# A decoder layer on one core: one projection each of K and Q with a shuffle on VectorE, x2 normalised by GpSimd, a mask by quarter-array products

**Profiler page.** How to read it: one execution, slowest core, us unless ns; L and a number is a source line. 1 busy time by engine, 2 the same in 40 slices (tenths; PEclk the granted TensorE clock), 3 DMA queues, 4 the chain that set the end, 5 groups by cost and what they waited for, 6 DMA issues and landing times. The chain is left out here.

```text
span 225.2 us, 6795 instructions
## 1 busy us (share of the span) xinstructions
PE 196.1 (87%) x2197; PEld 146.9 (65%) x2197; DVE 177.4 (79%) x579; ACT 115.8 (51%) x331; POOL 89.0 (40%) x161
## 2 busy tenths in 40 slices
PE   4978799999999999999999997987459999999920
PEld 1354476586686685685685774754229999999920
DVE  3236777888888888878999997889857999999950
ACT  2133553564654654554555653532046888888810
POOL 1024412522522522432423456655615155555551
PEclk9999999999999999999999999799755999999985
DMA  6632544534634666722212010010122133311000
GB/s 203 234 87 70 138 144 127 176 79 135 177 86 127 189 160 163 170 78 77 54 49 74 17 32 12 27 47 18 47 42 55 38 88 96 80 37 32 32 16 0
DMA packets 22594, 19.79 MB, mean 88 GB/s; under 512 B 6151, under 2 KB 17420, under 8 KB 22560
## 3 DMA queue, kind: packets, MB, share of 16 engines
q1 hardware_dynamic: 21024, 16.85, 27.9%
q0 software_dynamic: 1248, 2.12, 2.9%
q10 hardware_dynamic: 288, 0.39, 0.5%
HBM read 15.70 MB, written 4.10 MB: 88 GB/s over the span
## 5 line engine op out<-in xcount | busy, mean ns | idle before, releaser
L1189 POOL TENSOR_SCALAR ve<-mv 128x1 f32<-128x1 f32 x32 | 6.1, 191 | 70.8 <-DVE mv L853 42.3
L1255 POOL DMA_INDIRECT out<-res,xs x23 | 22.3, 970 | 23.6 <-DVE res L1168 22.1
L835 DVE TENSOR_REDUCE sc_max<-ps_sc 128x16 f32<-128x1024 f32 x16 | 19.5, 1222 | 12.8 <-PE ps_sc L432 12.8
L743 ACT ACTIVATE kbd<-qkt,cst 128x128 f32<-128x128 f32 x64 | 20.4, 390 | 10.6 <-POOL qkt L1237 10.6
L432 PE MATMUL ps_sc<-kbd,qkt 32*64 32x256 f32 x256 | 21.1, 398 | 5.2 <-ACT kbd L743 3.2
L645 PE MATMUL ps_sc<-w_sb,ht_sb 128*128 x184 | 24.8, 278 | 0.2 <-issue 0.2
L645 PEld LDWEIGHTS ps_sc<-w_sb,ht_sb 128*128 128x128 f32 x184 | 22.9, 196 | 0.4 <-issue 0.4
L707 ACT ACTIVATE p_sb<-s_sb,s_nmax 128x512 f32<-128x512 f32 x16 | 11.5, 720 | 22.4 <-DVE s_nmax L818 22.4
L699 ACT ACTIVATE pbt<-ps_bt 128x512 f32<-128x512 f32 x32 | 17.4, 595 | 10.9 <-PE ps_bt L469 10.9
L1248 POOL DMA_INDIRECT pages<-x,place_i x16 | 16.2, 1013 | 13.6 <-DVE place_i L1042 10.0
L512 PE MATMUL ps_s<-kt_sb,xt 128*128 128x512 f32 x32 | 19.3, 689 | 1.7 <-DMA xt<-in_x_t 1.7
(11 more groups left out here) (175 smaller groups left out, 471.7 us busy)
## 6 DMA issues: line engine op xcount, KB each, us to landing
x_and_scale<-in_x_and_scale SPq DMA_DIRECT2D x15, 320.0 KB, 3.4
near_sb<-in_w SPq DMA_DIRECT2D x8, 256.0 KB, 2.5
w_sb<-in_w SPq DMA_DIRECT2D x8, 256.0 KB, 3.9
pages<-blank SPq DMA_DIRECT2D x23, 65.0 KB, 3.7
xs<-pages SPq DMA_DIRECT2D x23, 65.0 KB, 1.9
xt<-in_x_t SPq DMA_DIRECT2D x16, 64.0 KB, 3.1
ct<-in_ctx_t SPq DMA_DIRECT2D x16, 64.0 KB, 1.9
mk<-in_mask SPq DMA_DIRECT2D x16, 32.0 KB, 1.9
```

What stands on the lines that cost most here:

```text
L743: mm = nc.scalar.activation(kbd[p.place][:, :, h, :], qkt[p.place][:, P:2 * P].rearrange("p (n k) -> p n k", n=2), ACT.Copy, scale=cst[:, ...
L835: nc.vector.tensor_reduce(sc_max[:, :], ps_sc[:, :].rearrange("p (h k) -> p h k", k=S), AX.X, ALU.max).then_inc(scmax_ready, 1)
L1255: pool.indirect_dma_start(out, bass.IndirectOffsetOnAxis(xs[done.index][:, D:D + 1].bitcast(U32), 0), res[done.place][:, :], None, bounds_ ...
```

**Old kernel.**

- median time: 227.4 us
- profiled execution: 227.02 us, span 225.2 us
- PE, DVE, ACT, POOL busy: 87%, 79%, 51%, 40% of the span
- granted TensorE clock, mean: 0.947 of full speed
- reduction of the scores (L835) starts, two slots in a row: 96.50 and 105.05 us
- x2 on VectorE (L871) in the slot between: 0.75 us, after 0.32 us of idle time
- in 90.00 to 98.50 us: PE, DVE, ACT, POOL busy: 8.35, 7.10, 4.60, 3.10 us, clock 1.00

**Reference program.**

```python
x = _layernorm(x + _L0_attn_ref(x, L0_attn_k, L0_attn_v, ...))
# cross-attention, _L0_xattn_ref(q=x, k=v=ctx_1024, mask, Wq, Wk, Wv, Wo, bo):
qh = (q @ Wq).reshape(B, S, NUM_HEADS, HEAD_DIM).transpose(0, 2, 1, 3)
kh = (k @ Wk).reshape(B, S, NUM_HEADS, HEAD_DIM).transpose(0, 2, 1, 3)
vh = (v @ Wv).reshape(B, S, NUM_HEADS, HEAD_DIM)
qh = _rope(qh)      # out_even = x1*cos - x2*sin, out_odd = x1*sin + x2*cos
kh = _rope(kh)
score = jnp.einsum('nhqd,nhkd->nhqk', qh, kh) / math.sqrt(HEAD_DIM)
score = jnp.where(mask == 0, jnp.float32(-10000.0), score)
attn = jax.nn.softmax(score, axis=-1)
out = jnp.einsum('nhqk,nkhd->nqhd', attn, vh).reshape(B, S, DIM) @ Wo + bo
x = _layernorm(x + out)
x = _layernorm(x + _L0_ffn_ref(x, ...))   # top-1 of 8 experts, 128 -> 512 -> 128
```

**Modification.**

- K and Q are projected once. VectorE's one product reads each of the two results twice, for cosine and sine, and a shuffle on VectorE then exchanges neighbouring partitions of the sine half; the sign of the sine moves with it. The weights lose 256 columns.
- The mask arrives with the two sequences' halves side by side in both orders (twice the bytes), and four products of 64 rows by 64 columns of the array put it into the accumulators, in place of two with the whole array.
- In slots with a stage `a`, x2 is normalised by POOL after its rope sum, where VectorE did it before; in the later slots VectorE still does it.
- In TensorE's slot the K projection moves ahead of the first half of the scores, and the transpose of x2 between the two halves.

```diff
...
@@ -531,22 +532,31 @@
                         pe.wait_ge(setup_done, SETUP)
                     pe.wait_ge(mb_ready, q.done)
                     wait_before(pe, sd_ready, q)
-                    for n in range(2):
-                        keep = mb[q.place][:, :].unsqueeze(1).to_broadcast([P, HEADS // 2, S])
-                        mm = nc.tensor.matmul(ps_sc[:, n * BANK:(n + 1) * BANK], ident_bf[:, :], keep, start=True,
-                                              stop=False)
+                    for far in range(2):
+                        for n in range(2):
+                            held = (n ^ far) * S
+                            keep = spread(mb[q.place][held:held + S, far * S:(far + 1) * S], 1, [S, HEADS // 2, S])
+                            mm = nc.tensor.matmul(ps_sc[n * S:(n + 1) * S, far * BANK:(far + 1) * BANK],
+                                                  ident_bf[held:held + S, held:held + S], keep, start=True, stop=False,
+                                                  tile_position=(held, n * S))
                     mm.then_inc(mask_set, 1)
-                    pe.wait_ge(kbd_ready, q.index * 2 + 2)
-                    pe.wait_ge(mask_set, q.done)
-                    score_rows(q, (0, 2)).then_inc(sc_half, 1)
                 if p:
                     if isinstance(p.index, int) and p.index == 0:
                         pe.wait_ge(proj_in, PROJ)
                     pe.wait_ge(ctx_in[p.place], (p.group + 1) * 32)
                     wait_before(pe, rope_ready, p)
-                    for n in range(2):
-                        nc.tensor.matmul(ps_p[:, (2 * n + 1) * P:(2 * n + 2) * P], w_qk[:, 2 * n + 1, :],
-                                         ct[p.place][:, :], start=True, stop=True)
+                    nc.tensor.matmul(ps_p[:, P:2 * P], w_qk[:, 1, :], ct[p.place][:, :], start=True, stop=True)
+                if q:
+                    pe.wait_ge(kbd_ready, q.index * 2 + 2)
+                    pe.wait_ge(mask_set, q.done)
+                    score_rows(q, (0, 2)).then_inc(sc_half, 1)
+                if c:
+
+                    pe.wait_ge(x2_ready, c.done)
+                    if not p:
+                        pe.wait_ge(rope_ready, NT)
+                        wait_before(pe, x2t_copied, c)
+                    nc.tensor.transpose(ps_x2t, x2[:, c.index, 0:D], ident).then_inc(x2t_ready, 1)
                 if q:
                     pe.wait_ge(sc_half, q.done)
                     score_rows(q, (1, 3)).then_inc(sc_ready, 1)
...
@@ -555,13 +565,6 @@
                 if p:
                     pe.wait_ge(x1_ready, p.done)
                     nc.tensor.transpose(ps_x1t, x1[p.place][:, :], ident).then_inc(x1t_ready, 1)
-                if c:
-
-                    pe.wait_ge(x2_ready, c.done)
-                    if not p:
-                        pe.wait_ge(rope_ready, NT)
-                        wait_before(pe, x2t_copied, c)
-                    nc.tensor.transpose(ps_x2t, x2[:, c.index, 0:D], ident).then_inc(x2t_ready, 1)
                 if q:
 
                     wait_before(pe, v_copied, q)
...
@@ -585,10 +588,8 @@
                     pe.wait_ge(x1t_copied, p.done)
                     if c:
                         pe.wait_ge(x2t_copied, c.done)
-                    for n in range(2):
-                        mm = nc.tensor.matmul(ps_p[:, 2 * n * P:(2 * n + 1) * P], w_qk[:, 2 * n, :], x1t[:, :],
-                                              start=True, stop=True)
-                    mm.then_inc(q_ready, 1)
+                    nc.tensor.matmul(ps_p[:, 0:P], w_qk[:, 0, :], x1t[:, :], start=True, stop=True
+                                     ).then_inc(q_ready, 1)
                 if c and c.index == BATCHES[0][1]:
                     rank(0)
                 if c:
...
@@ -844,6 +845,7 @@
 
             def second_sum(w):
                 dve.wait_ge(wo_ready, w.done)
+                wait_before(dve, x2_ready, w)
                 nc.vector.tensor_tensor(r2[:, :], ps_wo(w), x1b[:, bass.ts(w.index, D)], ALU.add).then_inc(r2_ready, 1)
                 dve.wait_ge(r2_ready, w.done)
                 nc.vector.bn_stats(st2[:, :], r2[:, :]).then_inc(st2_ready, 1)
...
@@ -857,8 +859,15 @@
                     dve.wait_ge(consts_in, CONSTS)
                 dve.wait_ge(q_ready, p.done)
                 wait_before(dve, qk_ready, p)
-                nc.vector.tensor_tensor(rope_cs[:, :], ps_p[:, :], cst[:, C_COS:C_COS + 4 * P],
+                nc.vector.tensor_tensor(rope_cs[:, :].rearrange("p (n c) -> p n c", n=2),
+                                        spread(ps_p[:, 0:2 * P], 1, [P, 2, 2 * P]),
+                                        cst[:, C_COS:C_COS + 4 * P].rearrange("p (n c) -> p n c", n=2),
                                         ALU.mult).then_inc(rope_ready, 1)
+
+            def swap_pairs(p):
+                dve.wait_ge(rope_ready, p.done)
+                nc.vector.stream_shuffle(rope_cs[:, 2 * P:4 * P], rope_cs[:, 2 * P:4 * P],
+                                         [lane ^ 1 for lane in range(32)]).then_inc(pairs_swapped, 1)
 
             def add_router_bias(c):
                 if c.index == 0:
...
@@ -919,8 +928,8 @@
                     rope_products(p)
                 if c:
                     add_router_bias(c)
-                if w:
-                    normalise2(w)
+                if p:
+                    swap_pairs(p)
                 first_sum(a)
 
             def slot(a, p, q, r, w, c):
...
@@ -1211,6 +1221,8 @@
                         root2(w)
                     if p:
                         rope_sum(p)
+                    if w:
+                        normalise2(w)
                 else:
                     if p:
                         rope_sum(p)
...
@@ -1231,8 +1243,13 @@
             def root2(w):
                 root(mv2[:, 1:2], ve2, var2_ready, ve2_ready, rstd2, rstd2_ready, w)
 
+            def normalise2(w):
+                pool.wait_ge(rstd2_ready, w.done)
+                nc.gpsimd.tensor_scalar(x2[:, w.index, 0:D], r2[:, :], mv2[:, 0:1], rstd2[:, 0:1], ALU.subtract,
+                                        ALU.mult).then_inc(x2_ready, 1)
+
             def rope_sum(p):
-                pool.wait_ge(rope_ready, p.done)
+                pool.wait_ge(pairs_swapped, p.done)
                 wait_before(pool, sc_ready, p, 2)
                 nc.gpsimd.tensor_tensor(qkt[p.place][:, :], rope_cs[:, 0:2 * P], rope_cs[:, 2 * P:4 * P],
                                         ALU.add).then_inc(qk_ready, 1)
...
@@ -1287,7 +1304,7 @@
     feature = np.arange(P)
     pair = (feature % HD) // 2
     cos, sin = np.cos(angle)[:, pair].T, np.sin(angle)[:, pair].T
-    sin = sin * np.where(feature % 2 == 0, -1.0, 1.0)[:, None]
+    sin = sin * np.where(feature % 2 == 0, 1.0, -1.0)[:, None]
     root = np.float32(1.0 / np.sqrt(HD))
     for n in range(2):
         c[:, C_COS + n * S:C_COS + (n + 1) * S] = cos * root
...
@@ -1318,17 +1335,17 @@
 
     i = {k: np.asarray(v) for k, v in inputs.items()}
     x = i["x"].reshape(NT * P, D)
-    swap = np.arange(D) ^ 1
+    mask = i["mask_Bx1xSxS2_ik1"].reshape(NT, 2, S, S)
 
     arrays = {
         "x_t": x.T,
         "x_and_scale": np.concatenate([x, np.repeat(i["x"][:, ::S // 4, :].reshape(B, T), S, axis=0)], axis=1),
         "ctx_t": i["ctx_1024"].reshape(NT * P, D).T,
-        "mask": i["mask_Bx1xSxS2_ik1"].reshape(NT * P, S),
+        "mask": np.concatenate([mask, mask[:, ::-1]], axis=3).reshape(NT * P, 2 * S),
         "attn_kt": i["L0_attn_k"][0].T,
         "attn_v": i["L0_attn_v"][0].reshape(TB, P, D).transpose(1, 0, 2),
         "weights": np.concatenate([
-            i["L0_xattn_Wq"], i["L0_xattn_Wk"], i["L0_xattn_Wq"][:, swap], i["L0_xattn_Wk"][:, swap],
+            i["L0_xattn_Wq"], i["L0_xattn_Wk"],
             i["L0_xattn_Wv"].reshape(D, HPAIR, 2, HD).transpose(0, 2, 1, 3).reshape(D, D),
             i["L0_xattn_Wo"].reshape(OCT, CG, PD, D).transpose(1, 0, 2, 3).reshape(D, D),
             i["L0_ffn_router_W"]], axis=1),
```

More of the change, by code:

```diff
@@ L112, in decoder_kernel @@
         v_sb = sb("v_sb", [P, TB, D])
[L113 to L117, removed]
+        w_sb = sb("w_sb", [P, 4 * D + E])
+        w_qk = w_sb[:, 0:2 * D].rearrange("p (n c) -> p n c", n=2)
+        w_v = w_sb[:, 2 * D:3 * D].rearrange("p (n c) -> p n c", n=2)
+        w_o = w_sb[:, 3 * D:4 * D]
+        r_w = w_sb[:, 4 * D:]
         bias_bc = sb("bias_bc", [P, D + E])
@@ L141, in decoder_kernel @@
         ct = [sb(f"ct{n}", [P, P]) for n in range(2)]
-        mk = [sb(f"mk{n}", [P, S], I32) for n in range(2)]
+        mk = [sb(f"mk{n}", [P, 2 * S], I32) for n in range(2)]
         x1b = sb("x1b", [P, NT * D])
@@ L149, in decoder_kernel @@
         ident_bf = sb("ident_bf", [P, P], BF16)
-        mb = [sb(f"mb{n}", [P, S], BF16) for n in range(2)]
+        mb = [sb(f"mb{n}", [P, 2 * S], BF16) for n in range(2)]
         sc_max = sb("sc_max", [P, HEADS])
@@ L314, in decoder_kernel @@
```

(1 more changed line is left out.)

**Effect.** Faster: a run takes 3.2% less time than it did.

The kernel after takes 220.22 us (median of 4, 220.11 to 220.60) against 227.58 us before on the same chip: a ratio of 0.968, 95% interval 0.966 to 0.971. The profiled execution took 220.11 us with a span of 218.3 us, where it was 225.2 us.

The account below looks back on a forecast made before the run. The prediction took the feedback from keys to keys, 7.7 us, as the new bound of the steady slot; ten times 0.8 plus about 0.7 us made 8.7 us saved, so 218.7 us, between 215.5 and 222.5.

Parts of the forecast that it names:

- TensorE's list as what sets the pace: Steady slots before the change: TensorE's in-order list is all but gapless and sets the slot of 8.55 us.
- the loop from keys to keys: Feedback around TensorE's list: keys, scores, largest scores, subtraction, rope, keys again; said to run close behind the list.
- What the list would lose: TensorE's list in a steady slot: shorter projections and mask and a filled gap leave about 7.5 us.
- half of the K projections: TensorE's list: the change takes about 0.35 of the K projections' 0.71 us.
- half of the Q projections: TensorE's list: the change takes about 0.30 of the Q projections' 0.61 us.
- mask by quarter products: TensorE's list: if four quarter-array products overlap, an estimated 0.2 of the mask's 0.59 us goes.
- K projection in the gap, x2's transpose between the halves: TensorE's list: the K projection fills the 0.15 us gap between mask and scores; x2's short transpose lies between score halves.
- The feedback as the new bound: Loop from keys to keys: gains a step, sums to 7.7 us and becomes the bound, 0.85 us under the old slot.
- x2 on POOL as off the path: VectorE's x2 (0.75 us, stretched beside POOL's sum) goes to POOL behind that sum, so off the loop.
- Ten steady slots at 0.8 us and 0.7 us elsewhere: Whole time: ten times 0.8 plus about 0.7 for ramp, smaller weight load and the rest makes 8.7 us.
- The strongest way to the other side: Shuffle or POOL's x2 far costlier, engines delaying each other, TensorE losing clock: slot up 0.2 us, about 230 us; slower 0.06.

**Why the prediction was right in its time and wrong in its bound.**

**The main cause.** The time fell from 227.58 to 220.22 us mainly because TensorE's in-order list, which sets the pace of the steady slots, became shorter: 8.55 to 7.94 us a slot. Eight such slots, one of them held up 0.6 us by a late load, make 3.9 of the 6.9 us of span that were won. Three quarters of the 0.61 us are the two projections that are no longer done twice. With both done twice again on TensorE, and all else of the change kept, the steady slot was 8.38 us and the time 224.33 us; with single projections as the only thing left of the change on TensorE, the slot was 8.10 us and the time 222.29 us (the shuffle and x2 on POOL stayed).

**TensorE's list as what sets the pace: right for the kernel before, and it holds after as well.** The prediction said that the list sets the slot and that the loop from keys to keys runs close behind. With the projections made single and nothing else changed on TensorE the slot fell by 0.45 us (8.55 to 8.10), as much as doubling them adds, although the loop had gained the shuffle. In the kernel after it was shown from three sides. Work added to the list lengthened the slot by what it weighs (0.44 us for two more projections). Taking the shuffle (0.44 us) out of the loop and off VectorE left the slot at 7.94 us. Giving x2 back to VectorE left it at 7.94 us too, and VectorE still waited 0.75 us for the scores. In the slots with routing work VectorE mostly had no idle time ahead of the reduction, before and after; what sets the pace there is not shown.

**What the list would lose: wrong, and the step that failed.** The prediction took 1.0 us off the list, from 8.55 to about 7.5 us. It got 0.61. Two terms were too large, and one, the mask, had the wrong sign in the order that was built. In the old order of TensorE's list the K projection stands between the two halves of the scores and the two transposes together; in the new one the K projection stands between mask and scores, and x2's transpose between the halves.

| term | foretold | measured, steady slot |
|---|---|---|
| half of the K projections | 0.35 us | 0.22 us |
| half of the Q projections | 0.30 us | 0.22 us |
| mask by quarter products | 0.2 us | a gain of 0.08 us in the old order (8.10 to 8.02), a loss of 0.11 us in the new (7.83 to 7.94) |
| K projection in the gap, x2's transpose between the halves | 0.15 us | 0.27 us with the whole-array mask (8.10 to 7.83), 0.08 us with quarters |

The projections were halved by their durations (0.71 and 0.61 us for two). A duration holds the time in which matmuls overlap: in the traces the second of two projections lengthens the step by only 0.22 us, where the duration of one alone is 0.39 to 0.49 us. What a step of an in-order list is worth is read from the starts of its neighbours.

**The quarter-array mask.** The four products do overlap: 0.41 us for the four against 0.59 for the two of the whole array. But they cost more than they save where whole-array products stand on both sides of them. With the mask put in by whole-array products and all else of the change kept, the slot fell to 7.83 us and the time to 217.80 us; this part of the change made the kernel slower. Eleven slots make about half of these 2.4 us; the other half stays open. In the trace the weights of a whole-array product are loaded while the product before it still runs; those of the quarter products come in with the first of them, after 0.76 us without a load, and the weights of the projection behind them after another 0.23 us. The Trainium skill, "TensorEngine Tiling (Array Packing)", section "Tiling Modes", says that changing the tiling mode drains TensorE. The trace agrees, with 0.09 us on the way in and 0.10 us on the way out. Other steps of TensorE fit the same price, by an estimate from their starts: the K projection takes 0.42 us between quarter mask and scores (which use 32 by 64 tiles), 0.32 us between whole-array mask and scores, and a projection behind another of its kind, with a whole-array product next, 0.22 to 0.23 us, so about 0.1 us for each change of tile size beside it. In the old order the products of the scores follow the mask directly; there the slot was still 0.08 us shorter with the quarter mask (8.10 to 8.02).

**The feedback as the new bound: right in its size, wrong as the bound.** The prediction put the loop from keys over scores, rope and shuffle back to the keys at 7.7 us and took that for the slot. In the steady slot after, it is 7.73 us from the start of the scores (49.95) to the end of the next keys (57.68), and with the 0.05 us from keys to scores that the trace shows where these do wait, about 7.8 us, an estimate. The list, at 7.94 us, stayed ahead of it, as the kernel without the shuffle shows: its slot was 7.94 us too. So the bound was missed because the list was taken 0.4 us too short. The loop is close behind, and while the pipeline fills it binds: without the shuffle the interval between the first two reductions fell from 7.21 to 6.73 us.

**x2 on POOL as off the path: right for the steady slots.** It took 0.80 us on POOL, behind the rope sum, and with x2 given back to VectorE these slots stayed at 7.94 us.

**Why the time came out near all the same.** Ten steady slots at 0.8 us and 0.7 us elsewhere were foretold, 8.7 us; 7.4 came. The steady slots fell short, with 3.9 us in eight of them by the profile, and the start and the end gave more: 1.25 us up to the third tile, 1.48 us in the last five intervals. That the two errors partly cancel is luck. Of the 1.25 us, 0.64 is an earlier first reduction, and partly chance: it started at 20.70 to 22.04 us in the seven profiles with the change or a part of it, and at 21.76 us before. The 1.48 us are 2.30 us gained in the four slots with routing work, for which the prediction had no price of its own beyond a smaller gain, and 0.82 us lost in the last interval (6.85 to 7.67 us), whose granted clock was 0.82 before and 0.65 after.

**The strongest way to the other side did not come.** The shuffle took 0.44 us, about as estimated, POOL's x2 0.80, and the granted clock from 36 to 105 us, which holds the steady slots, stayed at 1.00.

**What to carry to other kernels.**

Where one engine's in-order list is gapless, price a change by the distance between the starts of neighbouring steps, not by durations, and test the bound by taking something out of the rival loop: if the slot does not move, the loop was not the bound. Where two bounds lie 0.2 us apart, as they were foretold here, an error of 0.4 us in one of them names the wrong one. For a small-tile product between whole-array products on TensorE, count the way in and the way out as well. A change of several parts is worth splitting even when it wins: one of these parts lost.

**What had not been expected.**

A group of products in the other tiling, between whole-array products, costs about 0.2 us of list on the way in and out (0.09 and 0.10), nearly as much as a 128 by 128 by 128 f32 projection that follows another (0.22 us).

x2 on VectorE took 0.75 us when it ran at the same time as POOL's rope sum, in the kernel before, and 0.35 us when it started 0.18 us ahead of that sum, with x2 back on VectorE behind the shuffle.

In the profile after one slot was 8.56 us long (83.38 to 91.94): the K projection, now ahead of the scores, shares its wait with the load of a mask, and that load stood behind stores in the queue. From the timeline:

```profile
79.51 4.52 SPq L401 DMA_DIRECT2D pages<-blank  x8
...
85.50 0.43 SPq L366 DMA_DIRECT2D mk<-in_mask  x1
...
89.95 0.30 PEld L548 LDWEIGHTS ps_p<-ct,w_sb 128*128 128x128 f32 x2 [0.82 <-DMA mk<-in_mask]
```

A wait of its own for the mask was not tried. With single projections alone on TensorE, so in the old order, the profile has a slot of 8.48 us too, in which another load that came behind such stores (`xt`) was late; so the new order is not the whole of it.

While the pipeline drains, the granted clock was 0.50 of full speed, the lower level (1.2 GHz), over 6.4 us after, and 0.62 on average over 4.5 us before; in both TensorE had waited for keys shortly ahead (1.20 and 1.40 us). Windows after, then before (start and end, length, busy time of PE, PEld, DVE, ACT, POOL, clock, DMA):

```profile
132.00:138.40 6.40, 6.40 (x71) 4.84 (x75) 5.30 (x18) 2.65 (x9) 4.06 (x7) 0.50 0.08 23
```

```profile
139.50:144.00 4.50, 4.50 (x34) 3.58 (x26) 3.67 (x12) 1.20 (x5) 2.82 (x4) 0.62 0.09 30
```

The last interval between two reductions lies partly in it and took 7.67 us after and 6.85 us before. With the whole-array mask it took 6.46 us, the clock at 1.00 from 128 to 140 us, though TensorE had waited 1.20 us for keys there as well; the clock fell behind that interval, to 0.58 from 140 to 144 us. The last interval goes with the clock over all eight profiles: with the shuffle or the doubled projections it took 6.36 and 6.46 us at 1.00, 6.47 to 6.98 us at 0.78 to 0.82, and 7.67 and 7.69 us at 0.65 and 0.67; without the shuffle it took 5.97 us at 1.00. Why the clock fell earlier in one and later in the other stays open.
